# Graph network block: late layers keep the pre-activation in PSUM, and three reorderings around the first layer

## What was changed

The portions of indirect stores become 128, 64 and 16 pairs, where they were 104, 72 and 32. In the first layer's edge walk TensorE takes the units of a group before the attribute product of the next group; within a trip, the product of a trip's first group stays where it was. The transposes of `tA` and their copies are split: three blocks before the statistics products, two after them, two after the statistics; ScalarE's sum over `tA` comes last, and the next layer waits for it. In the merged walks VectorE writes the sum into the PSUM bank pair and takes the maximum from there into SBUF; TensorE refills a bank pair after the maximum (`msg`) where it did so after the sum (`pre`).

```diff
--- before.py
+++ after.py
@@ -49,7 +49,7 @@
 ROW = D + 4
 STAGES = 4
 PAIRS = NG * GC // 2
-PUT_ENDS = (0, 104, 176, PAIRS)
+PUT_ENDS = (0, 128, 192, PAIRS)
 
 
 UNITS_AT = [range(10 * j // UNROLL, 10 * (j + 1) // UNROLL) for j in range(UNROLL)]
@@ -1008,10 +1008,10 @@
             update_blocks(0)
 
 
-            def edge2(l, i, j):
+            def edge2(l, i, j, emptied="pre"):
                 g = i * UNROLL + j
                 pe.wait_ge(S["e_relu"], T["e_relu"] + g + 1)
-                pe.wait_ge(S["pre"], T["pre"] + g - 1)
+                pe.wait_ge(S[emptied], T[emptied] + g - 1)
                 for c in range(GC):
                     mm = pe.matmul(banks[:, 2 * (j % 2) + c // 2, (c % 2) * 256:(c % 2) * 256 + 256],
                                    e_ring[:, j % E_SLOTS, c * D:(c + 1) * D], W(f"ee{l}"), start=True, stop=True)
@@ -1037,6 +1037,16 @@
                 pe.wait_ge(S["low_ready"], T["low_ready"] + 1)
                 count_stats(T)
 
+            def turn_sources(lo, hi):
+                for n in range(lo, hi):
+                    t0, tiles = quads()[n]
+                    if n > 1:
+                        pe.wait_ge(S["turn_act"], T["turn_act"] + n - 1)
+                    for q in range(tiles):
+                        mm = pe.transpose(banks[:, 2 * (n % 2), q * D:(q + 1) * D], tA[:, (t0 + q) * D:(t0 + q + 1) * D],
+                                          ident[:, :])
+                    mm.then_inc(S["turn_mm"], 1)
+
             def two_passes(l):
                 for t in range(N_TILES):
                     mm = pe.matmul(st_ps[0:1, 0:2 * D], outdeg[:, t:t + 1], tN[:, t, :], start=(t == 0), stop=(t == N_TILES - 1))
@@ -1045,12 +1055,14 @@
                 with pe.Fori(0, TRIPS) as i:
                     edge2(l, i, 0)
                     for j in range(UNROLL):
+                        for m in UNITS_AT[j]:
+                            source_unit(i * 10 + m, m)
                         if j + 1 < UNROLL:
                             edge2(l, i, j + 1)
-                        for m in UNITS_AT[j]:
-                            source_unit(i * 10 + m, m)
                 pe.wait_ge(S["e_total"], T["e_total"] + 1)
                 count_edges2(T, l)
+                pe.wait_ge(S["u_add"], T["u_add"] + UNITS)
+                turn_sources(0, 3)
                 pe.wait_ge(S["stat_in"], T["stat_in"] + 2)
                 for h in range(2):
                     pe.matmul(x_ps[:, h:h + 1], sums_row[0:1, h * D:(h + 1) * D], ones[0:1, 0:1], start=True, stop=False)
@@ -1058,15 +1070,9 @@
                     mm = pe.matmul(x_ps[:, 2 + h:3 + h], sq_acc[:, h * D:(h + 1) * D], ones[:, 0:1],
                                    start=True, stop=True)
                 mm.then_inc(S["stat_mm"], 1)
+                turn_sources(3, 5)
                 statistics(l)
-                pe.wait_ge(S["e_total"], T["e_total"] + 1)
-                for n, (t0, tiles) in enumerate(quads()):
-                    if n > 1:
-                        pe.wait_ge(S["turn_act"], T["turn_act"] + n - 1)
-                    for q in range(tiles):
-                        mm = pe.transpose(banks[:, 2 * (n % 2), q * D:(q + 1) * D], tA[:, (t0 + q) * D:(t0 + q + 1) * D],
-                                          ident[:, :])
-                    mm.then_inc(S["turn_mm"], 1)
+                turn_sources(5, N_BLOCKS)
                 with pe.Fori(0, TRIPS) as i:
                     for j in range(UNROLL):
                         g = i * UNROLL + j
@@ -1081,6 +1087,7 @@
             def merged_pass(l):
                 for t in range(N_TILES):
                     pe.matmul(st_ps[0:1, 0:2 * D], outdeg[:, t:t + 1], tN[:, t, :], start=(t == 0), stop=False)
+                pe.wait_ge(S["e_total"], T["e_total"])
                 pe.matmul(st_ps[0:1, 0:2 * D], src_total[:, :], W(f"ee{l}"), start=False, stop=True)
                 for t in range(N_TILES):
                     pe.matmul(acc_ps[:, 0, 0:2 * D], src_sums[:, t, :], tN[:, t, :], start=(t == 0), stop=False)
@@ -1092,7 +1099,7 @@
                                        stop=(t == N_TILES - 1))
                 mm.then_inc(S["st_mm"], 1)
                 count_tables(T)
-                edge2(l, 0, 0)
+                edge2(l, 0, 0, "msg")
                 pe.wait_ge(S["stat_in"], T["stat_in"] + 2)
                 for h in range(2):
                     pe.matmul(x_ps[:, h:h + 1], sums_row[0:1, h * D:(h + 1) * D], ones[0:1, 0:1], start=True, stop=True)
@@ -1112,11 +1119,11 @@
 
                 with pe.Fori(0, TRIPS - 1) as i:
                     for j in range(UNROLL):
-                        edge2(l, i, j + 1)
+                        edge2(l, i, j + 1, "msg")
                         scatter2(i, j)
                 for j in range(UNROLL):
                     if j + 1 < UNROLL:
-                        edge2(l, TRIPS - 1, j + 1)
+                        edge2(l, TRIPS - 1, j + 1, "msg")
                     scatter2(TRIPS - 1, j)
                 pe_turn_window(pe, T, NG, (NG + 1) % 2, 2, merged_ps)
                 count_merged(T)
@@ -1757,13 +1764,13 @@
                         dve.wait_ge(S[f"rows_in{j}"], T[f"rows_in{j}"] + 16 * GC * (i + 1))
                         dve.wait_ge(S["ve_mm"], T["ve_mm"] + g + 1)
                         p = m_again[j].rearrange("p c f -> p (c f)")
-                        dve.tensor_tensor(p, p, edge_ps(j), ALU.add).then_inc(S["pre"], 1)
+                        dve.tensor_tensor(edge_ps(j), p, edge_ps(j), ALU.add).then_inc(S["pre"], 1)
                         w0 = dve_window_start(dve, g - LAG)
                         dve_wide(dve, T, wide, g, sums2)
                         dve_one_hot(dve, T, g, j)
                         dve.wait_ge(S["pre"], T["pre"] + g + 1)
-                        dve.tensor_tensor(m_again[j], m_again[j], low[:, :].unsqueeze(1).to_broadcast([D, GC, 2 * D]), ALU.max
-                                          ).then_inc(S["msg"], 1)
+                        dve.tensor_tensor(m_again[j], edge_ps(j).rearrange("p (c f) -> p c f", c=GC),
+                                          low[:, :].unsqueeze(1).to_broadcast([D, GC, 2 * D]), ALU.max).then_inc(S["msg"], 1)
                         dve_window(dve, T, g, w0, (j + LAG) % 2, 2, merged_ps)
                 finish(l, merged_ps)
                 count_merged(T)
@@ -2068,6 +2075,13 @@
             act_degrees(act, T, a1, ACT.Silu, col("upd_b1"))
             update_blocks()
 
+            def source_out(lo, hi):
+                for n in range(lo, hi):
+                    t0, tiles = quads()[n]
+                    act.wait_ge(S["turn_mm"], T["turn_mm"] + n + 1)
+                    act.activation(src_sums[:, t0:t0 + tiles, :], banks[:, 2 * (n % 2), 0:tiles * D]
+                                   .rearrange("p (t f) -> p t f", f=D), ACT.Identity, scale=2.0).then_inc(S["turn_act"], 1)
+
             def two_passes(l):
                 def relu_e(i, j):
                     act.wait_ge(S[f"slot_in{j % E_SLOTS}"], e_value(T, i, j))
@@ -2118,16 +2132,15 @@
                     for m in UNITS_AT[j]:
                         unit_relu((TRIPS - 1) * 10 + m + 1, m + 1)
                 count_edges2(T, l)
-                act.wait_ge(S["u_add"], T["u_add"] + UNITS)
-                act.activation(tA[:, :], tA[:, :], ACT.Identity, accum_out=src_total[:, :]).then_inc(S["e_total"], 1)
+                act.wait_ge(S["u_relu"], UNITS + 1)
+                source_out(0, 3)
                 act.wait_ge(S["stat_var"], T["stat_var"] + 1)
                 act.activation(CS, VAR, ACT.Sqrt, bias=eps_c[:, 0:1]).then_inc(S["stat_std"], 1)
+                source_out(3, 5)
                 act.wait_ge(S["low_ready"], T["low_ready"] + 1)
                 count_stats(T)
-                for n, (t0, tiles) in enumerate(quads()):
-                    act.wait_ge(S["turn_mm"], T["turn_mm"] + n + 1)
-                    act.activation(src_sums[:, t0:t0 + tiles, :], banks[:, 2 * (n % 2), 0:tiles * D]
-                                   .rearrange("p (t f) -> p t f", f=D), ACT.Identity, scale=2.0).then_inc(S["turn_act"], 1)
+                source_out(5, N_BLOCKS)
+                act.activation(tA[:, :], tA[:, :], ACT.Identity, accum_out=src_total[:, :]).then_inc(S["e_total"], 1)
                 with act.Fori(0, TRIPS) as i:
                     for j in range(UNROLL):
                         g = i * UNROLL + j
```

## The computation

```python
for l in range(3):
    x = jnp.concatenate([h[src], e], axis=1)
    x = x @ W1[l].T + b1[l]
    mu = jnp.mean(x, axis=0)
    var = jnp.var(x, axis=0)
    x = (x - mu) * jax.lax.rsqrt(var + BN_EPS) * gamma[l] + beta[l]
    x = jax.nn.relu(x)
    m = x @ W2[l].T + b2[l]
    h = jax.ops.segment_sum(m, dst, num_segments=n_nodes)
    if l < n_layers - 1:
        h = jax.nn.relu(h)
        e = jax.nn.relu(e)
```

## Baseline

| | us |
|---|---|
| device time, median of 3 | 3539.79 |
| profiled execution, its time / its span | 3541.47 / 3540.2 |
| PE, DVE, ACT, POOL busy | 2686.4, 2046.1, 1283.3, 2247.8 |
| first portion of indirect stores, first start to last | 78 to 345 |
| second portion | 403 to 588 |
| third portion | 1132 to 1214 |
| SyncE's load of stages for the third portion ends, table stores begin | 1208, 1210 |
| edge walk of the first layer, about | 1227 to 1838 |
| statistics and transposes after it | 1838 to 1857 |
| merged walks, first to last gather's surroundings | 2138 to 2702, 2775 to 3264 |
| POOL busy in the merged walks | 406.6 of 564, 381.1 of 489 |

### Profiler output for the unedited kernel

The page is one execution under the profiler, slowest core; times in us unless marked ns, Lnnn a source line. Parts: engine busy times, 40 slices in busy tenths (PEclk is TensorE's granted clock), DMA queues, the critical chain, the costliest instruction groups (busy, mean ns, idle before and its releaser), DMA issues. The chain is left out here.

```text
span 3540.2 us, 61132 instructions
## 1 busy us (share of the span) xinstructions
PE 2686.4 (76%) x13905; PEld 1789.3 (51%) x13905; DVE 2046.1 (58%) x3856; ACT 1283.3 (36%) x3147; POOL 2247.8 (63%) x2211
## 2 busy tenths in 40 slices
PE   1688894767767577777779997777779877777998
PEld 0234443555555355655556665555545555554444
DVE  8888594544444467766669845555554555555211
ACT  3776513433332355555557621111112111111211
POOL 1776376777777676666637647777764777776000
PEclk9799997877677899999989999888889888888999
DMA  2333435655553598888838745444434554443200
GB/s 90 102 107 96 163 108 166 194 171 166 163 168 110 173 293 290 295 276 282 279 117 309 272 134 149 142 143 143 141 112 124 148 144 143 139 143 110 117 1 19
DMA packets 305047, 570.21 MB, mean 161 GB/s; under 512 B 54465, under 2 KB 140406, under 8 KB 303510
## 3 DMA queue, kind: packets, MB, share of 16 engines
q1 hardware_dynamic: 204582, 299.39, 28.0%
q0 software_dynamic: 86528, 219.09, 20.8%
q10 hardware_dynamic: 13824, 50.34, 3.5%
HBM read 465.21 MB, written 103.66 MB: 161 GB/s over the span
## 5 line engine op out<-in xcount | busy, mean ns | idle before, releaser
L494 POOL DMA_INDIRECT region<-tab,idx_ring x624 | 649.5, 1041 | 331.0 <-issue 304.6
L1016 PE MATMUL psum<-w_all,region 128*128 128x256 f32 x2496 | 695.7, 429 | 128.0 <-ACT region L2076 94.0
L1016 PEld LDWEIGHTS psum<-w_all,region 128*128 128x128 f32 x2496 | 514.6, 216 | 231.9 <-issue 151.2
L2235 POOL DMA_INDIRECT by_tile<-stage,place x416 | 411.6, 989 | 258.1 <-issue 126.3
L494 POOL DMA_INDIRECT tA<-tab,idx_ring x312 | 331.5, 1063 | 95.1 <-issue 94.8
L571 PE MATMUL psum<-region 128*64 128x256 f32 (+1 forms) x1664 | 236.7, 408 | 201.5 <-DVE region L1765 118.9
L494 POOL DMA_INDIRECT tN<-tab,idx_ring x312 | 314.0, 1006 | 114.8 <-issue 92.9
L578 ACT COPY region<-psum 128x256 f32<-128x256 f32 (+1 forms) x420 | 143.1, 341 | 647.7 <-PE psum L571 647.7
L585 PEld LDWEIGHTS psum<-fold,region 128*128 128x128 f32 x1470 | 227.7, 218 | 161.9 <-issue 161.8
L1027 PE MATMUL psum<-region 128*128 128x256 f32 x1040 | 259.6, 394 | 59.3 <-ACT region L2097 45.8
L585 PE MATMUL psum<-fold,region 128*128 128x64 f32 x1470 | 290.5, 321 | 0.0
(11 more groups left out here) (393 smaller groups left out, 4850.2 us busy)
## 6 DMA issues: line engine op xcount, KB each, us to landing
region<-e_t SPq DMA_DIRECT2D x416, 256.0 KB
region<-by_tile SPq DMA_DIRECT2D x131, 264.0 KB, 2.9
stage<-e_rows SPq DMA_DIRECT2D x208, 132.0 KB
pre_dram<-region ACTq DMA_DIRECT2D x48, 512.0 KB, 4.7
pre_dram<-tN ACTq DMA_DIRECT2D x48, 512.0 KB, 6.3
region<-pre_dram SPq DMA_DIRECT2D x48, 512.0 KB
tN<-pre_dram SPq DMA_DIRECT2D x48, 512.0 KB, 5.0
tA<-dst_row SPq DMA_DIRECT2D x78, 256.0 KB
```

Source lines behind the costliest of these rows:

```text
L494: pool.indirect_dma_start(ring[j][:, c, at:at + width], None, table[:, :], bass.IndirectOffsetOnAxis(ap=idx_at(j, k)[:, c:c + 1], axis=0)) ...
L1016: mm = pe.matmul(banks[:, 2 * (j % 2) + c // 2, (c % 2) * 256:(c % 2) * 256 + 256], e_ring[:, j % E_SLOTS, c * D:(c + 1) * D], W(f"ee{l}") ...
L2235: pool.indirect_dma_start(by_tile[:, :], bass.IndirectOffsetOnAxis(ap=place[:, 2 * q + c:2 * q + c + 1], axis=0), stage[:, k, c, :], None) ...
```

## A guess before measuring

The prediction took GpSimd's issue of gathers to set the pace in the merged walks; 70 + 25 + 15 + 1 = 111 us took 3540 to 3429 us. It predicted 3432 us, range 3392 to 3480 us.

## Timing with the edit

Faster: a run takes 3.0% less time than it did.

The changed kernel takes 3433.0 us (median of four runs, 3429.07 to 3439.08) against 3539.01 us: a ratio of 0.9702, 95% interval 0.9687 to 0.9718. That is 106 us less. The profiled execution of it has a span of 3437.8 us, against 3540.2 us.

The account below looks back on a forecast made before the run.

Parts of the forecast that it names:

- The main term: Merged walks: the maximum reading PSUM stops holding GpSimd's gathers; three quarters of 94 us over 832 gathers, 70 us gain.
- the one-hots: Merged walks: these VectorE operations still hold GpSimd after the change, so only three quarters of the 94 us was taken.
- The refill of the bank after the maximum: Merged walks: costs nothing, because TensorE has already waited for that maximum to scatter.
- The standstill before the edge walk: Before the edge walk: 16 pairs fewer in the third portion end VectorE's 26.71 us idle on sorted rows; 25 us gain.
- the first two portions: Indirect stores: their larger total of 16 pairs lies behind other work and fills a gap; counted as nothing.
- Units first: Edge walk: removes part of VectorE's 134.5 us idle on unit products, though the attribute product comes later; 15 us gain.
- the fourth group: Edge walk: its attribute product stands behind a second unit whose input is made late; no separate size given.
- The transposes: Between statistics: moving them gives 1 us gain.
- The way to the other side: Edge walk: attribute products behind units starve VectorE in 78 one-unit groups, 2 us each, 156 us; about 3585 us; slower 0.05.

## Review

### Why the prediction was right

The prediction was 3432 us and the kernel takes 3433.0 us, down from 3539.01. The main term and its mechanism were right, but that the sum came out within 1 us is luck: the forecast added 70 us for the merged walks, 25 for the wait before the edge walk, 15 for the order of units and 1 for the transposes, and alone these measured 94, 26, -20 and -1 us. The merged walks gave 24 us more than forecast, and the order of units cost 20 us where 15 of gain were forecast. The step from the sum, 3429 us, to 3432 us was given no reason, nor was the lower end of the range, 3392 us.

- **VectorE's maximum with both operands in SBUF holds GpSimd's gathers, which set the pace of the merged walks: right, and the main cause.** With the sum in the PSUM bank and the maximum read from there, alone, the kernel took 3443.94 us against 3538.21 us, 94 us of the 106 us. The mean gather of the merged walks fell from 1.070 to 0.953 us, times 832 gathers 97 us. An added maximum of the same length costs 127 us with both operands in SBUF (3559.62 us) and nothing with one in PSUM (3432.9 us, the changed kernel 3433.0 us), so it is the place of the operand.
- **The size of that term: 70 us forecast, 94 us measured.** I took the excess over 0.95 us from one group of gathers (0.113 us, over all of them it is 0.120 us), and let a quarter of it stay for the one-hots. They hold little: before, 30 of the 832 gathers began inside one and were 3 us longer in all; in the changed kernel 76 are, by 8 us, and the mean gather is 0.955 us.
- **The refill of the bank after the maximum costs nothing: consistent with the runs.** With it in place the merged walks of 1075 us still wait for gathered rows. It was not tried apart from the rest.
- **The standstill before the edge walk: 25 us forecast, 26 us measured** with only the last portion of GpSimd's indirect stores cut from 32 to 16 pairs and the first two enlarged (3512.46 us against 3538.21), where the walk's first addition came 25.5 us earlier. I said that the first two portions, larger by 16 pairs, cost nothing; the first gather of the second sub-network's message stage came 4.4 us later with them. With portions of 120, 68 and 20 pairs it comes at 595.5 us where the changed kernel has 603.3.
- **Units first: 15 us of gain forecast, 20 us of loss measured** (3558.22 us with the order alone). Two steps failed. I took part of VectorE's 134.5 us of idle time on unit products as time to be won, but a register load, of the place in `tA` to which a unit's product is added, stood under that wait: when the products came earlier, VectorE idled 106.0 us on the load. With the load behind the long addition of squares, in a kernel with the products reordered too, the walk took 526.1 us for 564.1 us. And I named the fourth group but underrated it: its attribute product stands behind a second unit whose input is made late. In all thirteen trips that costs 1.2 us; in ten of them TensorE's granted clock also falls to 0.50 (1.2 GHz) after an idle time of 2.5 to 3.3 us, 1.7 us more, and the mean interval grows from 7.3 to 9.8 us. With the product put between the two units the changed kernel takes 3401.01 us.
- **The transposes: 1 us forecast, nothing measured** (3538.96 against 3538.21 us). A term of 1 us is below what the runs resolve.
- **The way to the other side,** attribute products that starve VectorE in one-unit groups by 2 us each (3585 us), did not come about: the intervals behind those groups moved by at most 0.5 us. It came about in one of the two-unit groups, where the product stands behind a second unit.

### What to carry to other kernels

Where GpSimd issues gathers back to back and sets the pace, look at what VectorE runs beside them: an operation with both inputs in SBUF lengthened a 0.95 us gather to 1.76 us, and the same operation with one input in PSUM left it alone, at the same cost to VectorE. A wait on another engine may hide a second wait under it, so before its time is counted as gain, look at the few cases in which the other engine was early: here 28 of 128 waits ahead of the unit's addition ended with no other engine's work and gave the load away. And before a product is moved behind others, take the group whose inputs are made last, not the usual one.

### What the runs showed of the hardware

- A gather that began inside a VectorE operation with two SBUF inputs ended 0.80 to 0.83 us after that operation did, whether the operation took 1.22 us (166 of 169 gathers in the kernel before, 199 of 199 with an added maximum) or 3.43 us. The three exceptions began within 0.02 us of the operation's start and took 0.95 us. Beside an operation with one PSUM input all took 0.95 us.
- A register load on VectorE left 1.0 us of idle time on average (106.0 us in 104 cases, 0.3 to 1.7 us each) behind an operation of 0.69 us, and none that the trace shows behind the addition of 1.2 us and the mask and one-hot that follow it.
- TensorE's granted clock stood at 0.50 in the 3 us after an idle time of 2.86 us, and eight matmuls of 128x256 then took 3.62 us, 1.97 us at 1.00. After idle times of 2.6, 3.1 and 3.3 us at the same place of other trips it stayed at 1.00.
